# Reflector products computed beside the reading of the tridiagonal, and eigenvectors updated inside PSUM

## The edit

In `read_tridiagonal`, GpSimd scales `refl` by the square roots of `tau`, TensorE forms all four Gram blocks and the transposes of V, and seven rounds of products (six squarings, the unit sum kept in the same bank through products with the identity) go over the four blocks side by side, with ScalarE copying every result out of PSUM. At the end `back` holds, per block, minus the inverse times V transposed. The constant `cut` has half its size, its product with the signs is one pass over nine levels, and `rho` takes eight products where it took 24 for the two widest levels. In `apply_reflectors` U is turned into PSUM and stays there: each block makes y = V transposed U and adds `back` times y to the banks. The 512 columns of U are two halves, one copied by ScalarE and one by VectorE.

```diff
@@ read_tridiagonal, tensor
+            for n, b in enumerate(blocks):
+                pe.wait_ge(scaled, n + 1)
+                for c in range(b, C):
+                    t = nc.tensor.matmul(bank[:, b, 0:P], V(c, b), V(c, b), start=(c == b), stop=(c == C - 1))
+                t.then_inc(product_ready, 1)
+            for n, b in enumerate(blocks):
+                pe.wait_ge(product_taken, n + 1)
+                for c in range(b, C):
+                    t = nc.tensor.transpose(bank[:, b, c * P:(c + 1) * P], V(c, b), m.ident[:])
+                t.then_inc(product_ready, 1)
+
+            def multiply(i):
+                for n, b in enumerate(blocks):
+                    if i == 0:
+                        pe.wait_ge(masked, n + 1)
+                    pe.wait_ge(product_taken, C * (i + 1) + n + 1)
+                    unit, power, turned_power = (bank[:, b, lo * P:(lo + 1) * P] for lo in range(3))
+                    if i == 0:
+                        nc.tensor.matmul(power, MT[:, b], M[:, b], start=True, stop=True)
+                        nc.tensor.matmul(unit, m.ident[:], M[:, b], start=False, stop=False, skip_group_check=True)
+                        nc.tensor.matmul(unit, m.ident[:], m.ident[:], start=False, stop=True, skip_group_check=True)
+                    elif i < SQUARINGS - 1:
+                        nc.tensor.matmul(bank[:, b, 0:2 * P], MT[:, b], XM[:, b], start=True, stop=False, skip_group_check=True)
+                        nc.tensor.matmul(unit, m.ident[:], X[:, b], start=False, stop=True, skip_group_check=True)
+                    else:
+                        nc.tensor.matmul(unit, MT[:, b], X[:, b], start=True, stop=False, skip_group_check=True)
+                        t = nc.tensor.matmul(unit, m.ident[:], X[:, b], start=False, stop=True, skip_group_check=True)
+                    if i < SQUARINGS:
+                        t = nc.tensor.matmul(turned_power, M[:, b], MT[:, b], start=False, stop=True, skip_group_check=True)
+                    t.then_inc(product_ready, 1)
+
+            for i in range(4):
+                multiply(i)
             pe.wait_ge(diag_ready, 3)
...
-                            t = nc.tensor.matmul(rhop[:, l, c:c + 1], m.ones[:], vals[:, l, j:j + 1], start=(j == g),
-                                                 stop=(j == g + w - 1))
+                            t = nc.tensor.matmul(rhop[:, l, g:g + w], m.ones[:], vals[:, l, j:j + 1].broadcast_to([P, w]),
+                                                 start=(j == g), stop=(j == g + w - 1))
             t.then_inc(rows_ready, 1)
+            for i in range(4, SQUARINGS + 1):
+                multiply(i)
+            for n, b in enumerate(blocks):
+                pe.wait_ge(product_taken, C * (SQUARINGS + 2) + n + 1)
+                nc.tensor.matmul(bank[:, b, b * P:], X[:, b], vT[:, b, b * P:], start=True, stop=True).then_inc(product_ready, 1)
@@ read_tridiagonal, scalar: copies in the order of the products
+            nc.scalar.activation(m.tau[:], m.tau[:], ACT.Sqrt).then_inc(root_done, 1)
...
+            for i in range(SQUARINGS - 1):
+                for b in blocks:
+                    take(m.vecT[:, b, 0:3 * P], bank[:, b, 0:3 * P])
...
@@ read_tridiagonal, gpsimd, ahead of its old work
+            pool.wait_ge(root_done, 1)
+            for b in blocks:
+                cols = m.refl[:, b:, b * P:(b + 1) * P]
+                nc.gpsimd.tensor_tensor(cols, cols, m.tau[:, b * P:(b + 1) * P].unsqueeze(1).broadcast_to([P, C - b, P]),
+                                        ALU.mult).then_inc(scaled, 1)
+            for n, b in enumerate(blocks):
+                pool.wait_ge(product_taken, n + 1)
+                nc.gpsimd.tensor_tensor(M[:, b], gram[:, b, :], m.upper[:], ALU.mult)
+                nc.gpsimd.tensor_tensor(MT[:, b], gram[:, b, :], m.lower[:], ALU.mult).then_inc(masked, 1)
@@ apply_reflectors, tensor
-                for i in range(SQUARINGS):
-                    pe.wait_ge(power_taken, n * (SQUARINGS + 1) + i + 1)
...
+            for b in blocks:
+                for h in range(2):
...
+                    for c in range(b, C):
+                        t = nc.tensor.matmul(tp[:, h, 0:HALF], m.refl[:, c, b * P:(b + 1) * P], u_half(h, c), start=(c == b),
+                                             stop=(c == C - 1))
+                    t.then_inc(ready[h], 1)
+                for h in range(2):
+                    pe.wait_ge(taken[h], y_count(b))
+                    for pair in pairs(b):
+                        for c in chunks(b, pair):
+                            t = nc.tensor.matmul(u_bank(h, c), m.back[:, b, c * P:(c + 1) * P], y[:, h], start=False, stop=True,
+                                                 skip_group_check=True)
+                        t.then_inc(ready[h], 1)
```

More of the change, by code:

```diff
@@ L36, in shape_constants @@
         "c_ramp": ((col - row) * 1e-11).astype(f),
-        "c_cut": (cut * 2.0 ** -0.5).astype(f).reshape(1, 9 * 2 * N),
+        "c_cut": (cut.sum(1) * 2.0 ** -0.5).astype(f).reshape(1, 9 * N),
         "c_upper": np.triu(np.ones((P, P), f), 1),
@@ L653, in _ @@
                     unit_correction(k + 1)
+SQUARINGS = 6
 LEVELS = (2, 4, 8, 16, 32, 64, 128, 256, 512)
@@ L666, in read_tridiagonal @@
     with ExitStack() as ctx:
-        step, diag_ready, rows_ready, alpha_ready, cut_loaded = sems(
-            nc, ctx, "t_step t_diag_ready t_rows_ready t_alpha_ready t_cut_loaded")
+        step, diag_ready, rows_ready, alpha_ready, cut_loaded, root_done, scaled, masked, product_ready, product_taken = sems(
+            nc, ctx, "t_step t_diag_ready t_rows_ready t_alpha_ready t_cut_loaded t_root_done t_scaled t_masked t_product_ready "
+                     "t_product_taken")
         sb = lambda n, *s: ctx.enter_context(nc.sbuf_tensor("t_" + n, [P, *s], F32))
-        diag, scr, drow, aoff, sgn, s = sb("diag", N), sb("scr", N), sb("drow", N), sb("aoff", N), sb("sgn", N), sb("s", 4)
+        diag, scr, drow, aoff, sgn, s = sb("diag", N), sb("scr", N), sb("drow", N), sb("aoff", N), sb("sgn", 2, N // 2, 2), sb("s", 4)
         acol, adiag, arow = sb("acol", C), sb("adiag", C, P), sb("arow", N)
         ocol, vals = sb("ocol", C), sb("vals", 9, C)
+        vT, gram = sb("vT", C, N), sb("gram", C, P)
+        X, M, MT, XM = (m.vecT[:, :, lo * P:hi * P] for lo, hi in ((0, 1), (1, 2), (2, 3), (0, 2)))
+        V = lambda c, b: m.refl[:, c, b * P:(b + 1) * P]
+        blocks = list(range(C))[::-1]
+        bank = ctx.enter_context(nc.psum_tensor("t_bank", [P, C, N], F32))
         row = ctx.enter_context(nc.psum_tensor("t_row", [P, N], F32))
@@ L679, in _ @@
         def _(sp):
-            sp.dma_start(m.cut[:].rearrange("p a b n -> p (a b n)"), m.cut_dram.broadcast_to([P, 18 * N])).then_inc(cut_loaded, 16)
+            sp.dma_start(m.cut[:].rearrange("p a n -> p (a n)"), m.cut_dram.broadcast_to([P, 9 * N])).then_inc(cut_loaded, 16)
             for b in range(B):
@@ L701, in _ @@
                     w = size // P
-                    for c in range(C):
-                        g = c // w * w
+                    for g in range(0, C, w):
                         for j in range(g, g + w):
-                            t = nc.tensor.matmul(rhop[:, l, c:c + 1], m.ones[:], vals[:, l, j:j + 1], start=(j == g),
-                                                 stop=(j == g + w - 1))
+                            t = nc.tensor.matmul(rhop[:, l, g:g + w], m.ones[:], vals[:, l, j:j + 1].broadcast_to([P, w]),
+                                                 start=(j == g), stop=(j == g + w - 1))
             t.then_inc(rows_ready, 1)
+            for i in range(4, SQUARINGS + 1):
[3 more added lines that the diff above has]
+                nc.tensor.matmul(bank[:, b, b * P:], X[:, b], vT[:, b, b * P:], start=True, stop=True).then_inc(product_ready, 1)
         @block.scalar
@@ L711, in _, with take @@
             nc.scalar.activation(acol[:], m.acol[:], ACT.Exp, scale=-1.0).then_inc(alpha_ready, 1)
+            nc.scalar.activation(m.tau[:], m.tau[:], ACT.Sqrt).then_inc(root_done, 1)
             act.wait_ge(rows_ready, 2)
             nc.scalar.activation(arow[:], arowp[:], ACT.Copy).then_inc(alpha_ready, 1)
+            copied = 0
+            def take(out, in_, scale=1.0):
+                nonlocal copied
+                copied += 1
+                act.wait_ge(product_ready, copied)
+                nc.scalar.activation(out, in_, ACT.Copy, scale=scale).then_inc(product_taken, 1)
+            for b in blocks:
+                take(gram[:, b, :], bank[:, b, 0:P], -1.0)
+            for b in blocks:
+                take(vT[:, b, b * P:], bank[:, b, b * P:])
+            for i in range(SQUARINGS - 1):
+                for b in blocks:
+                    take(m.vecT[:, b, 0:3 * P], bank[:, b, 0:3 * P])
+            parts = lambda t: t.rearrange("p (a q) -> p a q", a=2)[:, :, 0:P]
+            for b in blocks:
+                take(parts(m.vecT[:, b]), parts(bank[:, b]))
```

(113 more changed lines are left out.)

## The program it belongs to

```python
def reference(x, adj, ...):                 # x 16x512x128, adj 512x512, float32
    ...
    x = _layernorm(x + _L0_gnn_ref(x, adj, ...))      # 8 diffusion steps
    x = _layernorm(x + _L1_gnn_ref(x, adj, ...))      # attention
    x = _layernorm(x + _L2_gnn_ref(x, adj, ...))      # spectral filter
    x = _layernorm(x + _L3_gnn_ref(x, ..., src, dst)) # edge attention
    return x

def _L2_gnn_ref(features, A, W1, b1, W2, b2):
    ...
    L_norm = d_inv_sqrt[:, None] * L * d_inv_sqrt[None, :]
    _, U = jnp.linalg.eigh(L_norm)
    agg = jnp.einsum('mn,bnd->bmd', U.T, features)
    h = jax.nn.relu(agg @ W1 + b1)
    out = h @ W2 + b2
    return jnp.einsum('nm,bmd->bnd', U, out)
```

## Where the time went without the edit

| what | value |
|---|---|
| median of 3 runs (lowest to highest) | 3848.03 us (3845.37 to 3848.23) |
| the profiled execution's own time | 3840.77 us |
| its span in the trace | 3838.7 us |
| PE (TensorE matmul) busy | 3065.0 us, 80% |
| DVE (VectorE) busy | 3096.0 us, 81% |
| ACT (ScalarE) busy | 941.8 us, 25% |
| POOL (GpSimd) busy | 1223.9 us, 32% |
| mean granted TensorE clock | 0.792 |

### One profiled run, no edit

One profiled execution on the slowest core, in us unless ns is written; L12 is line 12 of the kernel. 1 busy time (PEld: TensorE's weight loads), 2 busy tenths in 40 slices (PEclk: granted clock), 3 DMA queues, 4 the chain that ended last, 5 costly groups with the idle time before them and its releaser, 6 DMA issues. The chain is left out here.

```text
span 3838.7 us, 82968 instructions
## 1 busy us (share of the span) xinstructions
PE 3065.0 (80%) x23093; PEld 1952.5 (51%) x23093; DVE 3096.0 (81%) x19795; ACT 941.8 (25%) x4206; POOL 1223.9 (32%) x4965
## 2 busy tenths in 40 slices
PE   5888888999999888888875588879796355779885
PEld 4666666555555444444445444545453234657533
DVE  7888888888888999898987888899899648963363
ACT  1222222222223333343430011101010003324303
POOL 2444444444445666677761111000000000001001
PEclk7555556786668999999995588989898677889967
DMA  1000000000000000000002000000000000000001
GB/s 64 2 2 2 2 2 2 2 2 2 2 2 2 2 2 2 2 2 2 2 26 69 1 1 1 1 1 1 1 1 0 0 1 0 0 1 1 1 0 44
DMA packets 23058, 24.34 MB, mean 6 GB/s; under 512 B 3024, under 2 KB 21328, under 8 KB 22096
## 3 DMA queue, kind: packets, MB, share of 16 engines
q1 hardware_dynamic: 22608, 19.17, 1.5%
HBM read 14.97 MB, written 4.19 MB: 5 GB/s over the span
## 5 line engine op out<-in xcount | busy, mean ns | idle before, releaser
L306 PE MATMUL h_vwp<-h_filler 128*128 128x512 bf16 (+2 forms) x2588 | 751.4, 385 | 0.0
L331 PEld LDWEIGHTS h_axp<-h_XV,x 128*128 128x128 bf16 x11514 | 434.1, 107 | 103.6 <-POOL h_XV L388 78.4
L857 PE MATMUL d_acc<-d_h,U 128*128 128x512 f32 x1024 | 464.3, 596 | 0.0
L331 PE MATMUL h_axp<-h_XV,x 128*128 128x4 bf16 x11514 | 425.6, 169 | 33.6 <-POOL h_XV L388 17.8
L397 POOL TENSOR_TENSOR h_root<-urow,h_minus_half 128x1 f32<-128x1 f32 x510 | 277.0, 543 | 372.4 <-DVE urow L563 372.2
L414 ACT ACTIVATE urow<-urow 128x1 f32<-128x1 f32 x510 | 103.5, 203 | 1088.0 <-DVE urow L587 1088.0
L367 PE MATMUL h_unitp<-h_XV,ident 128*128 128x64 f32 x1018 | 256.4, 342 | 142.6 <-POOL h_XV L407 142.2
L367 PEld LDWEIGHTS h_unitp<-h_XV,ident 128*128 128x128 f32 x1018 | 194.0, 237 | 342.2 <-issue 209.9
L358 PEld LDWEIGHTS h_sums<-h_P,ones 128*128 128x128 f32 x1020 | 194.9, 237 | 228.0 <-issue 227.9
L857 PEld LDWEIGHTS d_acc<-d_h,U 128*128 128x128 f32 x1024 | 185.8, 191 | 196.9 <-issue 196.9
L358 PE MATMUL h_sums<-h_P,ones 128*128 128x60 f32 (+3 forms) x1020 | 239.0, 323 | 57.3 <-DVE h_P L541 39.3
(11 more groups left out here) (575 smaller groups left out, 7245.3 us busy)
## 6 DMA issues: line engine op xcount, KB each, us to landing
cut<-in_c_cut SPq DMA_DIRECT2D x1, 4608.0 KB, 14.3
x<-in_x SPq DMA_DIRECT2D x16, 256.0 KB, 4.4
out<-x SPq DMA_DIRECT2D x16, 256.0 KB, 2.2
adj<-in_adj SPq DMA_DIRECT2D x1, 1024.0 KB, 5.2
below<-in_c_below SPq DMA_DIRECT2D x1, 1024.0 KB, 7.1
neps<-in_c_neps SPq DMA_DIRECT2D x1, 1024.0 KB, 8.4
UT<-in_c_ramp SPq DMA_DIRECT2D x1, 1024.0 KB, 10.3
same<-in_c_same SPq DMA_DIRECT2D x1, 448.0 KB, 9.7
```

Source lines behind the costliest of these rows:

```text
L306: nc.tensor.matmul(vwp[:, 0:w], filler[:, 0:P], filler[:, 0:w], start=True, stop=True, skip_group_check=True)
L331: t = nc.tensor.matmul(AX4[:, r, :], splits[version(k) % 2][i][:, c, r * P:(r + 1) * P], XVb[:, c, 2 * XS + 1::68], start=(c == c0 and i = ...
L857: i = nc.tensor.matmul(acc, m.mixT[:, c, r * P:(r + 1) * P], src[:, :, c, :], start=False, stop=(c == C - 1), skip_group_check=True)
```

## A guess before measuring

It took TensorE and VectorE taking turns to bound the reflector stage, and TensorE's queue as the reading stage's new limit. 3848 - 80 + 11 = 3779, less some 2 us for the merges: 3777 us, range 3760 to 3796.

## On the chip

Run time went down by 2.3%.

The kernel takes 3763.22 us (median of 4 runs, 3751.67 to 3766.83) where it took 3848.13 us beside it (4 runs, 3845.37 to 3848.68). The ratio is 0.9773 with a 95% interval of 0.9752 to 0.9794, so 84.9 us less.

The account below looks back on a forecast made before the run.

Parts of the forecast that it names:

- The rival, the clock: Reflector stage, follow-up forecast: most of the 88.9 us was low clock; filled gaps bring it below 75 us; no chance given.
- a gain of 80 us: Reflector stage: from 113.5 us to 28 us at full clock, about 33 us with part at half clock.
- 6 us for copies: Reflector stage: copies that the two column halves only partly hide, put at 6 us.
- 5 us for half clock: Reflector stage: 28 us at full clock becomes about 33 us with part of it at half clock.
- gave back 11 us: Reading stage, likeliest case: first 15 to 20 us at half clock, ending near 2058 us, not 2047.
- The prediction's other case: Reading stage: at full clock throughout, it would end near 2047 us, as before.
- The 2 us for the merges: Merges: some 2 us less because TensorE enters them at a higher clock.
- The way in which the kernel would have become slower: Reflectors 55 us, reading plus 25, both half clock: 3815 us; later stages plus 40: about 3855 us; chance of slower 0.02.

## Review

### Why the prediction was right, and where its sizes were off

**The main cause of the 84.9 us.** The reflector stage fell from 114.0 to 25.1 us because 24 squarings, four Gram matrices and four products with the power left a chain in which TensorE and VectorE took turns; the scaling and the transposes of the reflectors went with them. With only that work moved out of the stage, and U still updated in full width by VectorE alone, the stage took 46.1 us and the kernel 3781.83 us, so 67.9 of the 88.9 us came with them. The remaining 21.0 us came with the two column halves, the sums inside PSUM and ScalarE as second copying engine. About 7 us of those 21 were a lower clock in that run, by the lengths of its rows, so some 14 us, an estimate, belong to these three together; no run separates them.

**The rival, the clock.** The stage before ran partly at the lower of TensorE's two levels (0.50 from 3054 to 3072 us). With idle gaps filled by unneeded products, and the chain untouched, the mean clock of the stage was 0.96 where it had been 0.76, and the stage took 97.3 us. So the clock was 16.7 us of it, at most some 21 us (estimate), and not most. The Trainium skill says in "TensorE: Matmul & The Clock Gate", section "What's actually happening", that the throttled level is the default and that activity releases it; that run agrees (0.76 to 0.96), with nothing changed but TensorE's activity.

**The reflector stage: right in kind, mis-sized by 8 us.** The prediction gave it 28 us at full clock and 33 us with a part at half clock, a gain of 80 us. It took 25.1 us and gained 88.9. Products and transposes had been counted as 22.7 us, and TensorE was busy for 23.6 us by its records; so what the copies left uncovered was 1.5 to 2.4 us and not 6, and no stretch of the stage ran below 1.00. These are the two terms that were mis-sized: 6 us for copies, and 5 us for half clock. The second was not baseless, as the clock at that point differs from kernel to kernel: the one whose squarings went block by block ran the same reflector code in 28.0 us, with 0.50 in its first 4.2 us.

**The reading stage: the term that failed.** The prediction gave back 11 us here, from 15 to 20 us of half clock (which would lose 7.5 to 10 us, so even its own terms give a little less). The stage took 38.8 us where it took 39.0. The step that failed was to read the clock of the new work off the old: rho's products, one column wide, kept TensorE busy for 10.3 us at 0.50, and the new work, 128 columns and more, had another clock. After the change 128-column products began at 2018.6 us, and the clock was 1.00 from 2024 us on. Behind rho's narrow products, which ran from 2040.0 to 2043.3 us, it was at the lower level: a pair of records of 256 columns took 1.03 us instead of 0.60, until 2046.7 us.

The trace before already held the counterexample: behind its own 128-column products (2009.1 to 2012.9 us) its clock was 1.00 for over 2 us; rho's products, the stretch that the prediction read, came only at 2021.9 us.

The prediction's other case, full clock throughout and an end as before, met the measured end, but partly by luck. Half clock among the moved products still cost some 2 us (an estimate: the clock was 0.89 over the 3.6 us of the first products and 0.51 over 3.4 us behind rho's), while the Gram matrices and transposes took 3.6 us where 4.4 had been counted.

**That the stage did not grow has two causes, both measured.** The smaller cut, the single product with the signs and eight narrow products for 24 shorten the reading to 22.9 us by themselves (kernel before with that part alone: 3832.42 us against 3850.95). The moved work then fills it up to 38.8 us. With the moved work in a stage of its own behind the reading the two stages take 57.2 us together and the kernel 3778.59 us, so the overlap is worth 18.4 us. Taking the four blocks side by side is what keeps the queue full. With the rounds of one block after those of the other the stage took 74.6 us and the kernel 3794.34 us: some 24 us of the 35.8 us more are waits for ScalarE's 0.49 us copy, and some 13 us a clock of 0.50, which held for 30 us behind rho's narrow products (both estimates from the rows of that run).

**The 2 us for the merges did not come.** The prediction took them off for a TensorE that enters the merges at a higher clock. The merges take 995.1 us after 994.7; from 2066 us on the clock was 0.50 again.

**The sum.** Forecast -80 + 11 - 2 = -71 us; the four stages from the reading on gave -0.2 + 0.4 - 88.9 + 1.8 = -86.9 us, and the medians -84.9 us. The two missed terms, 8.9 us in the reflectors and 11.2 us in the reading, point the same way. A clock thought too low accounts for the second and for about 5 us of the first, copies that hid better for most of the rest; 3763.22 us lies in the range of 3760 to 3796 but near its lower end. The way in which the kernel would have become slower, both stages at half clock and the later ones too, did not occur: the layers behind took 684.6 us after 682.8.

### What to carry to other kernels

A chain in which two engines hand small tiles to each other costs its hand-overs, even when the engines are fast (here 97.3 us at a mean clock of 0.96): look for the part that depends on early data only, and run its independent instances side by side in a stage where the first engine stands idle. Before counting that idle time as free, see what else holds the stage's end; here the room had to be made first, by 16 us. When costing the moved work, take its clock from rows of products of the same width and with as few gaps between them, and give both levels as separate cases.

### What the runs showed of the hardware that was not expected

- The granted clock was 0.50 all through 10.3 us in which TensorE was 99% busy with one-column products. In the kernel after it was 1.00 ahead of 3.3 us of products two and four columns wide, and at the lower level behind them, for some 3.4 us.
- With the rounds block by block, TensorE idle for 0.58 us in most rounds, the clock was 1.00 for 24 us, and 0.50 for 30 us behind rho's narrow products: the same rounds ran at either level. The forecast had a lower clock add up to 10 us; it added some 13.
- In the old squaring chain, with added products in the gaps, the clock was 0.95 to 1.00 for 82 us.
- The same, untouched Householder stage ended between 2008.1 and 2024.9 us in seven profiled executions. Its mean clock over the first 2005 us was 0.77 in the execution that ended it first and 0.74 in the one that ended it last, 0.75 or 0.76 in the others; what sets the clock there was not tried.
